# Shared expert's second layer with the weights stationary and 512 tokens moving, in a hybrid block kernel on one core

## The chip, the cores and the metric

The kernel runs on one core of a Trainium2 chip. The metric is the device time of one execution in microseconds (us), the median over runs. The core has a matrix engine (TensorE, PE; its weight loads are listed apart as PEld), VectorE (DVE), ScalarE (ACT), GpSimd (POOL), and a queue engine (SP, in the rows SPq) that here only issues transfers. They run in parallel, each through its own list of instructions in order, and wait for each other on semaphores.

## What is computed

Four layers act in turn on x, 4 batches of 512 tokens with 128 channels: attention, a mixture of experts, a scan layer with gates, and the mixture of experts again with the same weights. Each adds its result to x.

```python
x = x + attention(layernorm(x))
x = x + ffn(layernorm(x))
x = x + scan(layernorm(x))
x = x + ffn(layernorm(x))

# ffn
weights[token, e] = score of e if e is one of the token's two best of 8 experts, else 0
h = gelu(x @ W1[e].T + b1[e]);  eo = h @ W2[e].T + b2[e]        # each expert, 128 -> 512 -> 128
combined = sum over e of weights[:, e] * eo[e]
shared = gelu(x @ Ws1.T + bs1) @ Ws2.T + bs2                    # every token, 128 -> 512 -> 128
return shared + combined
```

The change is in the last line but one: the product with `Ws2` (the second layer of the shared expert), in both ffn layers (`r` = 0 and 1).

## The kernel before

x stays in SBUF as `x_all`, tokens on the partitions. Each ffn layer has two stages. The first goes batch by batch and I call it the *round* of a batch: normalize (`tokens` on DVE), turn the tokens on PE (`tokens_T`, line 1192), copy them on ACT (line 859), split them into two f16 parts on DVE (`tokens_split`, lines 1680 and 1681), gate scores on PE (`gates`, lines 1199 and 1202), the choice of experts on DVE (`choose`, `place`) with counts from PE (`ranks`, lines 1211 and 1213), the scatter of token rows to DRAM on POOL, and the shared expert. The second stage (`tiles`) then goes through 39 tiles of 128 rows, each with its expert's weights, and its results come back with `combine`.

The shared expert of a batch is: `shared_up` (line 1222) multiplies in 12 products of 512 tokens into four banks of PSUM; `shared_hidden` on ACT takes the GELU (line 875) and the high f16 part (line 884); `shared_low` on DVE takes the low f16 part (line 1759) in two halves; `shared_down` (line 1241) multiplies with the second layer's weights; `bias_outputs` (line 1250) multiplies the routing weights, turned, with the table of second-layer biases `b2`; `shared_add` on DVE adds both to `x_all` (line 1765 with the scale `down_back`, and line 1769). f32 products are split by PE in several records, f16 ones are not.

In the first ffn layer the four rounds of the shared expert follow each other (the code after `route_T(0, 0)`), with `map_tiles` of DVE, which works out the tiles, between batches 0 and 1; `result(b)` is `bias_outputs` and then `shared_down`. SP issues the first weights of `tiles` only when the last `shared_low` is done (`own_low_ready`). PE goes through 18 warming products (`stay_awake`, line 1173) before the first tile.

In the second ffn layer the rounds are woven into the scan layer, in a loop over `i` from 0 to 5: iteration `i` combines and starts the scan of batch `i`, ends the scan of batch `i - 1` and makes its tokens, and chooses and multiplies the shared expert of batch `i - 2`. Both happen together for `i` = 2, 3 and 4; `i` = 5 has the shared expert of batch 3 alone, and then come the tiles.

The order of work on each engine is written by hand; `bank_order` lists in which order PE gives out the eight PSUM banks, and must agree with it.

Of the kernel before, what the change touches and what calls it, by code (L numbers as in the profile page):

```python
# [14 lines left out]
P = 128  # L15
D = 128
B = 4
# [119 lines left out]
def bank_order():  # L137

    order = []

    def of_shared(r, b):
        return [("su", r, b, c) for c in range(C)]

    def of_tiles(r):
        for k in range(NT + LAG):
            if k < NT:
                yield ("tr", r, k)
            if 1 <= k <= NT:
                yield ("up", r, k - 1)
            if k >= LAG:  # L150
                yield ("dn", r, k - LAG)

    def of_result(b):
        return [("ba", 0, b), ("sd", 0, b)]

    def of_choice(b):
        return [("gr", 0, b), ("rt", 0, b)]

    order += [("gx", 0, 0), ("gx", 0, 1), ("gg", 0, 0), ("gx", 0, 2), ("gg", 0, 1), ("gg", 0, 2)] + of_choice(0)
    order += [("gx", 0, 3), ("gg", 0, 3), ("wa",), ("sw",)] + of_shared(0, 0) + of_choice(1) + of_result(0) + of_choice(2)  # L160
    order += of_shared(0, 1) + of_choice(3) + of_result(1)
    for b in range(2, B):
        order += of_shared(0, b) + of_result(b)
    order += of_tiles(0)
    for i in range(B + 2):
        if 1 <= i <= B:
            order += [("y", i - 1, 0), ("y", i - 1, 1)]
        if i < B:
            order += [("sx", i)]
        if i >= 2:  # L170
            order += [("gr", 1, i - 2)]
        if i < B:
            order += [("dt", i), ("xs", i, 0), ("xs", i, 1), ("xc", i, 0), ("xc", i, 1)]
        if i >= 2:
            order += of_shared(1, i - 2)
        if 1 <= i <= B:
            order += [("mo", i - 1)]
        if i >= 2:
            order += [("rt", 1, i - 2), ("sd", 1, i - 2), ("ba", 1, i - 2)]
        if 1 <= i <= B:  # L180
            order += [("gx", 1, i - 1), ("gg", 1, i - 1)]
    return order + list(of_tiles(1))


# [16 lines left out]
def hybrid_block_kernel(nc, x_in, wqkv_in, wo_in, bo_in, w1_in, b1_in, w2_in, b2_in, wg_in, gate_rows_in,  # L201
# [3 lines left out]
    with ExitStack() as ctx:  # L205
# [140 lines left out]
        xs = part(heads_arena, 6144, [2, 2, L])  # L346
        hid = part(arena, 0, [C, L])
        hid16 = part(arena, 2048, [2, C, L], F16)
        wt = part(arena, 0, [WT, WROW], F16)
        w1t = wt.rearrange("p n (w f) -> p n w f", w=2)  # L350
        yg = part(arena, 4096, [B, TT, 2, D])
# [120 lines left out]
        def routeT_of(r, b):  # L472
            return routeT4[:, b] if r == 0 else routeT[:]
# [291 lines left out]
        def _(act):  # L765
# [103 lines left out]
            def shared_hidden(r, b):  # L869
                g = r * B + b  # L870
                for c in range(C):
# [5 lines left out]
                    if c % 2 == 1:  # L877
                        act.wait_ge(bank_free[of], count_of(("su", r, b, c)))
                        act.wait_ge(bank_free[bank_of(("su", r, b, c - 1))], count_of(("su", r, b, c - 1)))
                        if g >= 1:  # L880
# [3 lines left out]
                        nc.scalar.activation(hid16[:, 0, two], hid[:, two], ACT.Identity,  # L884
                                             scale=hid_scale[:]).then_inc(own_high_ready, 1)

            def route_T(r, b):
                g = r * B + b
                of = take2(("rt", r, b))
                if r == 1 and b >= 1:  # L890
                    before = ("ba", r, b - 1)
                    act.wait_ge(bank_full[bank_of(before)], count_of(before))
                nc.scalar.copy(routeT_of(r, b), ps[0:X, of, :]).then_inc(bank_free[of], 1)
# [56 lines left out]
            scan_constants()  # L950
            shared_hidden(0, 0)
            route_T(0, 1)
            route_T(0, 2)
            shared_hidden(0, 1)
            route_T(0, 3)
            shared_hidden(0, 2)
            shared_hidden(0, 3)
            tiles(0)
            for i in range(B + 2):
                if i < B:  # L960
                    scan_first(i)
                if 1 <= i <= B:
                    scan_gates(i - 1)
                if i < B:
                    scan_projected(i)
                if i >= 2:
                    shared_hidden(1, i - 2)
                    route_T(1, i - 2)
                if 1 <= i <= B:
                    tokens_T(1, i - 1)  # L970
                    gates(1, i - 1)
# [3 lines left out]
        def _(pe):  # L975
# [255 lines left out]
                full(("rt", r, b), mm)  # L1231

            def shared_down(r, b):
                g = r * B + b
                to = give2(("sd", r, b))
                for c in range(C):
                    if c % 2 == 0:
                        pe.wait_ge(own_low_ready, g * 2 + c // 2 + 1)
                    for k, (w, v) in enumerate(PRODUCTS):
                        for t in range(TT):  # L1240
                            mm = pe.matmul(ps[:, to, t * D:(t + 1) * D], hid16[:, v, c, t * P:(t + 1) * P], w2[:, w, E, c, :],  # L1241
                                           start=(c == 0 and k == 0 and t == 0), stop=(c == C - 1 and k == 2),
                                           skip_group_check=True)
                full(("sd", r, b), mm)

            def bias_outputs(r, b):
                to = give2(("ba", r, b))
                read2(("rt", r, b))
                for t in range(TT):
                    mm = pe.matmul(ps[:, to, t * D:(t + 1) * D], routeT_of(r, b)[:, t * P:(t + 1) * P], b2[:], start=True, stop=True)  # L1250
                full(("ba", r, b), mm)

            def tiles(r):
# [107 lines left out]
                route_T(0, b)  # L1361

            def result(b):
                bias_outputs(0, b)
                shared_down(0, b)


            pe.wait_ge(q2T_ready, PAIRS)
# [33 lines left out]
            for i in range(B + 2):  # L1402
                if 1 <= i <= B:
                    scan_outputs(i - 1)
                if i < B:
                    scan_first(i)
                if i >= 2:
                    ranks(1, i - 2)
                if i < B:
                    scan_project(i)  # L1410
                if i >= 2:
                    shared_up(1, i - 2)
                if 1 <= i <= B:
                    scan_project_back(i - 1)
                if i >= 2:
                    route_T(1, i - 2)
                    shared_down(1, i - 2)
                    bias_outputs(1, i - 2)
                if 1 <= i <= B:
                    tokens_T(1, i - 1)  # L1420
                    gates(1, i - 1)
            tiles(1)

        @block.vector
        def _(dve):
# [335 lines left out]

            def shared_add(r, b):
                x_flat = x_all[:, b].rearrange("p t d -> p (t d)")
                of = take2(("sd", r, b))
                nc.vector.scalar_tensor_tensor(x_flat, ps[:, of, :], down_back[:], x_flat, ALU.mult,
                                               ALU.add).then_inc(bank_free[of], 1)
                dve.wait_ge(bank_free[of], count_of(("sd", r, b)))
                of = take2(("ba", r, b))
                nc.vector.tensor_tensor(x_flat, ps[:, of, :], x_flat, ALU.add).then_inc(bank_free[of], 1)
                dve.wait_ge(bank_free[of], count_of(("ba", r, b)))  # L1770
# [147 lines left out]
            for i in range(B + 2):  # L1918
# [19 lines left out]
                if 1 <= i <= B:  # L1938
                    scan_add(i - 1)
                    norm_stats(x_all[:, i - 1], post_link, X_SCALE)  # L1940
                if i >= 2:
                    shared_add(1, i - 2)
                if 1 <= i <= B:
                    tokens(1, i - 1)
                    tokens_split(1, i - 1)
            tiles(1)
            for b in range(B):
# [82 lines left out]
```

## Time and profile before

| | us |
|---|---|
| median of 3 runs | 678.8 (676.41 to 680.54) |
| profiled execution, device time | 676.86 |
| its span, first to last instruction | 675.0 |
| TensorE busy | 513.4 |
| VectorE busy | 500.4 |
| ScalarE busy | 336.7 |
| GpSimd busy | 275.6 |
| mean granted TensorE clock | 0.874 of full |

Busy times are totals over stages with different limits; which engine ends a stage is read from the order of time. The two stretches that matter here are 288 to 348 us (the shared expert's rounds of the first ffn layer, up to its first tile) and 480 to 582 us (iterations 2 to 5 of the loop).

### The profile page before, as it was taken

Reading aid. Unit: us, or ns where it says so; the run is one execution under the profiler, and the core shown is the slowest. Engines: PE = TensorE matmul, PEld = TensorE weight load, DVE = VectorE, ACT = ScalarE, POOL = GpSimd, SP = SyncE. Lnnn points to the kernel's source line nnn. Section 1 sums busy time; section 2 is a strip of 40 time slices with the busy share of each in tenths; the row PEclk is TensorE's granted clock in tenths of the full one; section 3 lists DMA queues with packets and bytes.
Section 4 is the critical chain, followed back from the end, with each engine's and each line's share of the span. In section 5 each row is a group of like instructions: output and inputs, shape, how many; then the busy total and the mean of one; then the engine's idle time right before and its main releaser. Section 6 shows DMA issues by size and latency. Waiting matters only on the chain. (4 is left out here: it accounts for less than half of the span.)

```text
span 675.0 us, 15184 instructions
## 1 busy us (share of the span) xinstructions
PE 513.4 (76%) x5474; PEld 363.6 (54%) x5474; DVE 500.4 (74%) x1405; ACT 336.7 (50%) x460; POOL 275.6 (41%) x292
## 2 busy tenths in 40 slices
PE   1478879787978896874869899885978676898970
PEld 1445546455645564752648788323444454687860
DVE  6788885877597888749347898378989677398965
ACT  1145554475657766243536787131526335287850
POOL 6007302901380003777205677211435165066760
PEclk9779897899899999566898999977879686899995
DMA  7999700000041000011046773400000000676816
GB/s 258 340 335 334 216 2 1 1 2 2 1 136 41 2 2 1 13 45 48 25 130 195 235 224 128 137 0 0 22 13 28 4 33 25 193 212 194 271 61 187
DMA packets 59502, 69.10 MB, mean 102 GB/s; under 512 B 7373, under 2 KB 46790, under 8 KB 59174
## 3 DMA queue, kind: packets, MB, share of 16 engines
q1 hardware_dynamic: 54886, 58.76, 28.0%
q0 software_dynamic: 4544, 9.38, 4.1%
q8 instruction: 45, 0.74, 0.4%
q14 instruction: 27, 0.22, 0.1%
HBM read 37.23 MB, written 30.88 MB: 101 GB/s over the span
## 5 line engine op out<-in xcount | busy, mean ns | idle before, releaser
L734 POOL DMA_INDIRECT y_dram<-arena,goes_to x78 | 93.5, 1199 | 86.2 <-DVE goes_to L1787 83.1
L1523 DVE TENSOR_REDUCE row_maxima<-ps 128x2 f32<-128x256 f32 (+3 forms) x128 | 98.3, 815 | 24.7 <-PE ps L1038 24.1
L779 ACT ACTIVATE probs<-ps 128x768 f32<-128x768 f32 (+1 forms) x96 | 82.6, 883 | 65.7 <-PE ps L1063 65.6
L592 POOL TENSOR_TENSOR rstd<-var_eps,minus_half 128x4 f32<-128x4 f32 x16 | 17.0, 1063 | 180.9 <-DVE var_eps L1460 180.9
L726 POOL DMA_INDIRECT rows_dram<-probs,idx x64 | 67.3, 1052 | 43.2 <-DVE idx L1723 25.8
L901 ACT ACTIVATE arena<-ps,up_back 128x512 f32<-128x512 f32 x78 | 53.6, 687 | 52.1 <-PE ps L1282 51.9
L1296 PE MATMUL ps<-w,probs 128*128 x312 | 61.2, 277 | 11.8 <-issue 7.0
L1282 PE MATMUL ps<-arena 128*128 128x128 f16 x936 | 66.1, 221 | 1.1 <-DMA arena<-weights_dram 1.0
L1282 PEld LDWEIGHTS ps<-arena 128*128 128x128 f16 x936 | 59.8, 99 | 11.5 <-DMA arena<-weights_dram 1.7
L1793 DVE SCALAR_TENSOR_TENSOR probs<-arena,hid_scale,probs 128x512 f16<-128x512 f32 x78 | 58.5, 750 | 3.8 <-ACT probs L906 3.7
L906 ACT ACTIVATE probs<-arena,hid_scale 128x512 f16<-128x512 f32 x78 | 56.3, 722 | 2.5
L1297 PE MATMUL ps<-w,probs 128*128 x312 | 56.8, 222 | 0.0
L1033 PE MATMUL ps<-heads_arena 48*128 48x128 bf16 (+3 forms) x256 | 39.0, 319 | 18.3 <-DVE row_maxima L1523 11.5
L1801 DVE TENSOR_REDUCE arena<-ps 128x128 f32<-128x256 f32 x78 | 33.1, 424 | 21.7 <-PE ps L1297 15.1
L1058 PE MATMUL ps<-q2T,heads_arena 50*128 50x512 bf16 (+3 forms) x256 | 39.6, 318 | 8.8 <-ACT probs L779 4.4
L1241 PE MATMUL ps<-w,arena 128*128 128x128 f16 x384 | 30.4, 252 | 20.8 <-DVE arena L1759 20.8
L1083 PE MATMUL ps<-probs,v_tok 128*32 128x256 f32 (+3 forms) x512 | 44.2, 466 | 2.5 <-ACT probs L779 2.5
L1241 PEld LDWEIGHTS ps<-w,arena 128*128 128x128 f16 x384 | 28.4, 115 | 23.0 <-issue 19.9
L1296 PEld LDWEIGHTS ps<-w,probs 128*128 128x128 f16 x312 | 30.9, 99 | 16.8 <-issue 13.7
L1173 PE MATMUL ps<-w,ident_f 128*128 128x512 f16 x120 | 34.4, 443 | 4.0 <-DVE x_all L1822 2.1
L1038 PE MATMUL ps<-mask_qk,neg_eye 64*128 64x128 bf16 x512 | 36.1, 227 | 0.0
L875 ACT ACTIVATE arena<-ps,b,up_back 128x512 f32<-128x512 f32 x32 | 23.4, 769 | 22.4 <-PE ps L1222 22.3
(245 smaller groups left out, 1166.0 us busy)
## 6 DMA issues: line engine op xcount, KB each, us to landing
arena<-weights_dram SPq DMA_DIRECT2D x78, 256.0 KB
rows_dram<-grids SPq DMA_DIRECT2D x2, 8840.0 KB, 44.1
qk_sb<-rows_dram SPq DMA_DIRECT2D x78, 65.0 KB
arena<-in_w SPq DMA_DIRECT2D x2, 2304.0 KB
arena<-y_dram SPq DMA_DIRECT2D x32, 128.0 KB, 2.7
weights_dram<-w SPq DMA_DIRECT2D x2, 1152.0 KB, 6.7
y_dram<-arena,goes_to POOLq DMA_INDIRECT x78
x_all<-in_x SPq DMA_DIRECT2D x4, 256.0 KB, 8.2
```

Source lines behind the costliest of these rows:

```text
L726: nc.gpsimd.indirect_dma_start(rows_dram[r].ap(), bass.IndirectOffsetOnAxis(ap=idx[:, r, b, t, k:k + 1], axis=0), xrow_words_of(r, b)[:, t ...
L734: nc.gpsimd.indirect_dma_start(y_dram.ap(), bass.IndirectOffsetOnAxis(ap=goes_to[:, n % YT:n % YT + 1], axis=0), y_t[:, n % YT, :], None). ...
L779: nc.scalar.activation(probs[:, n % 2, :, PROB_AT[u]:PROB_AT[u] + size], ps[:, of:of + 2, 0:size], ACT.Exp).then_inc(slot_free[slot_of(("T ...
L901: nc.scalar.activation(hid_t[:, n % HT, :], ps[:, of, :], ACT.Gelu, scale=up_back[:]).then_inc(bank_free[of], 1)
L906: nc.scalar.activation(hid16_t[:, n % HT, 0, :], hid_t[:, n % HT, :], ACT.Identity, scale=hid_scale[:]).then_inc(high_t_ready, 1)
L1083: mm = pe.matmul(ps[group:group + OW, PV_BANK, j * P:L], v_flat[:, at_v:at_v + OW], probs[:, n % 2, h, at[j]:at[j] + L - P * j], start=(p ...
L1241: mm = pe.matmul(ps[:, to, t * D:(t + 1) * D], hid16[:, v, c, t * P:(t + 1) * P], w2[:, w, E, c, :], start=(c == 0 and k == 0 and t == 0), ...
L1282: mm = pe.matmul(ps[:, to, c * P:(c + 1) * P], w1t[:, s % WT, w, c * P:(c + 1) * P], xgT[:, n % GT, v, :], start=False, stop=(v == 1), ski ...
L1296: pe.matmul(halves, hid16_t[:, n % HT, 0, c * P:(c + 1) * P], parts, start=(c == 0), stop=False, skip_group_check=True)
L1297: mm = pe.matmul(halves[:, 0, :], hid16_t[:, n % HT, 1, c * P:(c + 1) * P], parts[:, 0, :], start=False, stop=(c == C - 1), skip_group_che ...
L1523: ins = nc.vector.tensor_reduce(row_maxima[:, t, 2 * p:2 * p + 2], ps[:, of:of + 2, o:o + keys], AX.X, ALU.max)
L1793: nc.vector.scalar_tensor_tensor(hid16_t[:, n % HT, 1, :], hid_t[:, n % HT, :], hid_scale[:], hid16_t[:, n % HT, 0, :], ALU.mult, ALU.subt ...
```

## The change

The product of the shared expert's second layer is turned around: the weights are the stationary operand and stay for 512 moving tokens, so a batch has 12 products in place of 48. The result then has the channels on the partitions. A new step on ACT, `shared_back`, scales it with `down_back` and copies it to SBUF (`ownT`, a part of `heads_arena` that is free then). A new step on PE, `own_outputs`, first makes the four products of `bias_outputs` in a bank, then adds to the same bank four f32 products of `ownT` with the identity, which turn the result back. DVE's `shared_add` loses its scaled add and keeps the plain one. In the first ffn layer `shared_down` now comes before the bias products; in the loop `own_outputs` comes after `tokens_T` of the next batch and before its `gates`, and on DVE `tokens` comes before `shared_add`.

```diff
+            def shared_back(r, b):
+                g = r * B + b
+                of = take2(("sd", r, b))
+                if g >= 1:
+                    before = ("ba", (g - 1) // B, (g - 1) % B)
+                    act.wait_ge(bank_full[bank_of(before)], count_of(before))
+                nc.scalar.activation(ownT, ps[:, of, :], ACT.Identity, scale=down_back[:]).then_inc(bank_free[of], 1)
...
             route_T(0, 1)
+            shared_back(0, 0)
             route_T(0, 2)
             shared_hidden(0, 1)
             route_T(0, 3)
-            shared_hidden(0, 2)
-            shared_hidden(0, 3)
+            shared_back(0, 1)
+            for b in range(2, B):
+                shared_hidden(0, b)
+                shared_back(0, b)
...
                     shared_hidden(1, i - 2)
                     route_T(1, i - 2)
+                    shared_back(1, i - 2)
...
             def shared_down(r, b):
...
                     for k, (w, v) in enumerate(PRODUCTS):
-                        for t in range(TT):
-                            mm = pe.matmul(ps[:, to, t * D:(t + 1) * D], hid16[:, v, c, t * P:(t + 1) * P], w2[:, w, E, c, :],
-                                           start=(c == 0 and k == 0 and t == 0), stop=(c == C - 1 and k == 2),
-                                           skip_group_check=True)
+                        mm = pe.matmul(ps[:, to, :], w2[:, w, E, c, :], hid16[:, v, c, :], start=(c == 0 and k == 0),
+                                       stop=(c == C - 1 and k == 2))
                 full(("sd", r, b), mm)
 
-            def bias_outputs(r, b):
+            def own_outputs(r, b):
+
                 to = give2(("ba", r, b))
                 read2(("rt", r, b))
                 for t in range(TT):
-                    mm = pe.matmul(ps[:, to, t * D:(t + 1) * D], routeT_of(r, b)[:, t * P:(t + 1) * P], b2[:], start=True, stop=True)
+                    pe.matmul(ps[:, to, t * D:(t + 1) * D], routeT_of(r, b)[:, t * P:(t + 1) * P], b2[:], start=(t == 0), stop=False,
+                              skip_group_check=True)
+                read2(("sd", r, b))
+                for t in range(TT):
+                    mm = pe.matmul(ps[:, to, t * D:(t + 1) * D], ownT[:, t * P:(t + 1) * P], ident[:], start=False, stop=True,
+                                   skip_group_check=True)
                 full(("ba", r, b), mm)
...
             def result(b):
-                bias_outputs(0, b)
                 shared_down(0, b)
+                own_outputs(0, b)
...
                     shared_down(1, i - 2)
-                    bias_outputs(1, i - 2)
                 if 1 <= i <= B:
                     tokens_T(1, i - 1)
+                if i >= 2:
+                    own_outputs(1, i - 2)
+                if 1 <= i <= B:
                     gates(1, i - 1)
...
             def shared_add(r, b):
                 x_flat = x_all[:, b].rearrange("p t d -> p (t d)")
-                of = take2(("sd", r, b))
-                nc.vector.scalar_tensor_tensor(x_flat, ps[:, of, :], down_back[:], x_flat, ALU.mult,
-                                               ALU.add).then_inc(bank_free[of], 1)
-                dve.wait_ge(bank_free[of], count_of(("sd", r, b)))
                 of = take2(("ba", r, b))
...
                     norm_stats(x_all[:, i - 1], post_link, X_SCALE)
+                    tokens(1, i - 1)
                 if i >= 2:
                     shared_add(1, i - 2)
                 if 1 <= i <= B:
-                    tokens(1, i - 1)
                     tokens_split(1, i - 1)
```

On PE, this is the order from `shared_up` of batch 2 of the first ffn layer to the end of its rounds, before the change (`heads_arena,w` is `shared_up`, `b,q_tok` the bias products, `w,arena` `shared_down`, `w,ident_f` the warming products).

```order
L1222 MATMUL ps<-heads_arena,w 128x512 x12
L1250 MATMUL ps<-b,q_tok 128x128 x4
L1241 MATMUL ps<-w,arena 128x128 x48
L1222 MATMUL ps<-heads_arena,w 128x512 x12
L1250 MATMUL ps<-b,q_tok 128x128 x4
L1241 MATMUL ps<-w,arena 128x128 x48
L1173 MATMUL ps<-w,ident_f 128x512 x18
```

The same place after the change (line numbers move by 18; `arena,w` is `shared_down` and `ident,heads_arena` the turning back).

```order
L1240 MATMUL ps<-heads_arena,w 128x512 x12
L1259 MATMUL ps<-arena,w 128x512 x12
L1268 MATMUL ps<-b,q_tok 128x128 x4
L1272 MATMUL ps<-ident,heads_arena 128x128 x4
L1240 MATMUL ps<-heads_arena,w 128x512 x12
L1259 MATMUL ps<-arena,w 128x512 x12
L1268 MATMUL ps<-b,q_tok 128x128 x4
L1272 MATMUL ps<-ident,heads_arena 128x128 x4
L1191 MATMUL ps<-w,ident_f 128x512 x18
```

The bias products have moved from ahead of `shared_down` to behind it, with the turning back after them, and both stand ahead of the next batch's `shared_up`.

On PE in iteration 3 of the loop, before (from `route_T` of batch 1 to the scan outputs of batch 2; line 1192 is `tokens_T`, 1199 and 1202 the gates, 1347 the scan outputs).

```order
L1230 MATMUL ps<-ident,route 9x128 x4
L1241 MATMUL ps<-w,arena 128x128 x48
L1250 MATMUL ps<-b,routeT 128x128 x4
L1192 MATMUL ps<-ident,heads_arena 128x128 x4
L1199 MATMUL ps<-gate_rows,ones 128x32
L1202 MATMUL ps<-wg,heads_arena 128x8 x4
L1347 MATMUL ps<-k_tok,cm 128x512 x2
```

The same place after (1210 is `tokens_T`, 1217 and 1220 the gates).

```order
L1248 MATMUL ps<-ident,route 9x128 x4
L1259 MATMUL ps<-arena,w 128x512 x12
L1210 MATMUL ps<-ident,heads_arena 128x128 x4
L1268 MATMUL ps<-b,routeT 128x128 x4
L1272 MATMUL ps<-ident,heads_arena 128x128 x4
L1217 MATMUL ps<-gate_rows,ones 128x32
L1220 MATMUL ps<-wg,heads_arena 128x8 x4
L1370 MATMUL ps<-k_tok,cm 128x512 x2
```

Bias products and turning back now stand between `tokens_T` and the gates.

On DVE in the same iteration, before (1765 and 1769 are `shared_add`, 1466 `tokens`, 1680 and 1681 `tokens_split`, 1866 the start of `scan_y` of the next iteration).

```order
L1460 SCALAR_TENSOR_TENSOR var_eps<-sq_sum,mean_dif 128x4
L1765 SCALAR_TENSOR_TENSOR x_all<-ps,down_back,x_all 128x512
L1769 TENSOR_TENSOR x_all<-ps,x_all 128x512
L1466 TENSOR_SCALAR heads_arena<-x_all,mean,rstd 128x128 x4
L1680 CAST heads_arena<-heads_arena 128x512
L1681 TENSOR_TENSOR heads_arena<-heads_arena 128x512
L1866 SCALAR_TENSOR_TENSOR q_tok<-heads_arena,dv,ps 128x512 x2
```

The same place after.

```order
L1485 SCALAR_TENSOR_TENSOR var_eps<-sq_sum,mean_dif 128x4
L1491 TENSOR_SCALAR heads_arena<-x_all,mean,rstd 128x128 x4
L1790 TENSOR_TENSOR x_all<-ps,x_all 128x512
L1705 CAST heads_arena<-heads_arena 128x512
L1706 TENSOR_TENSOR heads_arena<-heads_arena 128x512
L1887 SCALAR_TENSOR_TENSOR q_tok<-heads_arena,dv,ps 128x512 x2
```

One instruction is gone, and the one that is left of `shared_add` stands between `tokens` and `tokens_split`.

## Rows read from the trace of the kernel before

**Rows 1.** The page: busy times and counts of instructions.

```profile
PE 513.4 (76%) x5474; PEld 363.6 (54%) x5474; DVE 500.4 (74%) x1405; ACT 336.7 (50%) x460; POOL 275.6 (41%) x292
```

**Rows 2.** Chain that ended last: start us, us, what.

```profile
531.27 1.80 PE ps L1202 x8
533.08 3.72 PE ps L1347 x4
...
558.29 1.82 PE ps L1202 x8
...
570.68 5.28 PE ps L1241 x48
...
577.40 3.99 PE ps L1173 x18
```

**Rows 3.** Timeline of PE, 298 to 348: start, us, [idle before <- releaser].

```profile
298.41 5.28 PE L1241 MATMUL ps<-w,arena 128*128 128x128 f16 x48 [3.48 <-DVE arena L1759]
303.48 0.23 PE L1211 MATMUL ps<-sel,counts 128*128 128x32 bf16 x1
...
319.61 4.96 PE L1241 MATMUL ps<-w,arena 128*128 128x128 f16 x48 [5.52 <-DVE arena L1759]
324.41 2.75 PE L1222 MATMUL ps<-heads_arena,w 128*128 128x512 f16 x12
327.09 1.15 PE L1250 MATMUL ps<-b,q_tok 9*128 9x128 f32 x8
...
331.77 1.51 PE L1241 MATMUL ps<-w,arena 128*128 128x128 f16 x24 [0.85 <-DVE arena L1759]
...
341.84 4.05 PE L1173 MATMUL ps<-w,ident_f 128*128 128x512 f16 x18
347.15 0.27 PE L1270 MATMUL ps<-ident_f,qk_sb 128*128 128x128 f16 x2 [1.26 <-DMA qk_sb<-rows_dram]
```

**Rows 4.** Timeline of DVE in the first ffn layer's rounds.

```profile
307.68 0.74 DVE L1765 SCALAR_TENSOR_TENSOR x_all<-ps,down_back,x_all 128x512 f32<-128x512 f32 x1
...
318.20 2.46 DVE L1759 SCALAR_TENSOR_TENSOR arena<-arena,hid_scale 128x1024 f16<-128x1024 f32 x2
```

**Rows 5.** Timeline of SP's queue: its first transfer for the tiles.

```profile
343.60 0.35 SPq L551 DMA_DIRECT2D arena<-weights_dram  x1
```

**Rows 6.** Timeline of PE, f32 products in three places.

```profile
275.10 2.06 PE L1107 MATMUL ps<-wo,attT 128*128 128x128 f32 x8
...
312.02 2.07 PE L1250 MATMUL ps<-b,q_tok 9*128 9x128 f32 x8
...
487.12 1.95 PE L1355 MATMUL ps<-rope_c,v_tok 128*128 128x128 f32 x16
```

**Rows 7.** Timeline of ACT: a scaled copy out of PSUM.

```profile
483.88 0.69 ACT L929 ACTIVATE probs<-ps,conv 128x512 f32<-128x512 f32 x1 [0.27 <-PE ps L1340]
```

**Rows 8.** Timeline of DVE in iteration 2 of the loop.

```profile
495.44 0.74 DVE L1765 SCALAR_TENSOR_TENSOR x_all<-ps,down_back,x_all 128x512 f32<-128x512 f32 x1
...
496.94 1.11 DVE L1466 TENSOR_SCALAR heads_arena<-x_all,mean,rstd 128x128 f32<-128x128 f32 x4
...
500.28 0.69 DVE L1681 TENSOR_TENSOR heads_arena<-heads_arena 128x512 f16<-128x512 f32 x1
```

**Rows 9.** Timeline of POOL in iteration 2.

```profile
495.60 1.04 POOL L592 TENSOR_TENSOR rstd<-var_eps,minus_half 128x4 f32<-128x4 f32 x1 [3.59 <-DVE var_eps L1460]
```

**Rows 10.** Timeline of PE in iteration 2.

```profile
497.43 1.13 PE L1192 MATMUL ps<-ident,heads_arena 128*128 128x128 f32 x4 [1.58 <-DVE heads_arena L1466]
499.29 0.60 PE L1199 MATMUL ps<-gate_rows,ones 2*128 2x32 f32 x2 [0.72 <-issue]
```

**Rows 11.** Windows of PE: stretch, its length, PE busy (records), granted clock, DMA share, GB/s.

```profile
276.00:280.00 4.00, 4.00 (x24) 0.50 0.00 0
...
325.00:330.00 5.00, 3.83 (x30) 1.00 0.08 27
...
499.00:500.00 1.00, 0.71 (x3) 0.50 0.00 0
```

More of the change, by code:

```diff
@@ L153, in of_result @@
     def of_result(b):
-        return [("ba", 0, b), ("sd", 0, b)]
+        return [("sd", 0, b), ("ba", 0, b)]
     def of_choice(b):
@@ L178, in bank_order @@
         if i >= 2:
-            order += [("rt", 1, i - 2), ("sd", 1, i - 2), ("ba", 1, i - 2)]
+            order += [("rt", 1, i - 2), ("sd", 1, i - 2)]
         if 1 <= i <= B:
-            order += [("gx", 1, i - 1), ("gg", 1, i - 1)]
+            order += [("gx", 1, i - 1)]
+        if i >= 2:
+            order += [("ba", 1, i - 2)]
+        if 1 <= i <= B:
+            order += [("gg", 1, i - 1)]
     return order + list(of_tiles(1))
@@ L348, in hybrid_block_kernel @@
         hid16 = part(arena, 2048, [2, C, L], F16)
+        ownT = heads_arena[:, 2304:2304 + L]
         wt = part(arena, 0, [WT, WROW], F16)
@@ L1417, in _ @@
                     shared_down(1, i - 2)
-                    bias_outputs(1, i - 2)
                 if 1 <= i <= B:
                     tokens_T(1, i - 1)
+                if i >= 2:
+                    own_outputs(1, i - 2)
+                if 1 <= i <= B:
                     gates(1, i - 1)
```

## The prediction

> **What bounds the kernel now.** I read the page first. PE and DVE are both busy for three quarters of the span [rows 1], so neither bounds the whole, and a total saved on either says nothing. The chain that ended last comes next: it passes through the code of this change in the loop, and by way of PE. It holds the gates and the scan outputs of iteration 3, the gates of iteration 4, then the last `shared_down` and the 18 warming products behind it [rows 2]. The chain does not reach back to the first ffn layer, so there I read the timelines. PE waits there for DVE's `shared_low` again and again (3.48, 5.52 and 0.85 us in the rows shown), and after each `shared_down` goes at once into the next thing (`ranks` at 303.48, `shared_up` at 324.41) [rows 3]. DVE runs from `place` of batch 2 to `shared_low` of batch 1 without idle time; `shared_add` of batch 0 lies in that stretch [rows 4]. SP issues the first weights at 343.60, after the last `shared_low` [rows 5], and PE's first tile waits 1.26 us for rows behind its warming products [rows 3]. So the first rounds are a ring of PE, ACT and DVE in which what PE does between `shared_down` and the next `shared_up` is on the path, and what it does between `shared_up` and `shared_down` is hidden in a wait.
>
> **The products themselves.** At full clock 24 narrow ones take 1.51, so 48 take 3.0; the 12 products of 512 in `shared_up` take 2.75 [rows 3]. At half clock 48 narrow ones take 5.28, 0.110 each, and 12 wide ones at four times that are 5.28 as well [rows 3]. I take a saving of 0.1 a batch, at most 0.25: the weight loads that go away were already hidden.
>
> The Trainium skill (TensorE: Matmul & The Clock Gate, Back-to-back issue gap) gives for streams of loads and products about 81 ns a product of 128 columns and about 131 ns of 512. By it 48 narrow would be 3.9 and 12 wide 1.6, a gain of 2.3 a batch. The trace disagrees on both sizes: 1.51 over 24 is 63 ns, 2.75 over 12 is 229 ns [rows 3].
>
> **The new and moved work on PE.** The trace shows no turning back by an ordinary f32 product; it is bounded by other f32 products of the same size: 8 of them (16 records) take 1.95 at full clock, so 4 take 1.0; 4 (8 records) take 2.06 at half clock [rows 6]. The bias products take 1.15 at full [rows 3] and 2.07 at half clock [rows 6]. So `own_outputs` is 2.1 at full and 4.1 at half clock. ACT's `shared_back` between them is like the scaled copy of 0.69 [rows 7]; with about 0.1 for the semaphore it ends inside the bias products (1.15), so it costs nothing. Ahead of PE's products it would cost 0.8 each time.
>
> **First ffn layer.** Clock full at 325 to 330 [rows 11], and about so from the end of each `shared_down`.
> - Batch 0: bias products leave the wait of 3.48 and go behind `shared_down`. `ranks` of batch 2 come 2.1 − 0.1 = 2.0 later. DVE waits for them, and passes it on, less the 0.77 from the start of its lost scaled add to the next (0.74 and a gap) [rows 4]: `shared_low` of batch 1 is 1.2 late.
> - Batch 1: another 2.0, so `shared_up` of batch 2 is 3.2 late. Batch 2: 2.1 (its second half waits for DVE, so a faster product saves nothing), so that of batch 3 is 5.3 late, and with it the last `shared_low` and SP's first weights.
> - Batch 3: PE ends 2.1 later still, 7.4 in all, less the 1.26 that it waited for rows: 6.1. Between the two starts, 5.3 and 6.1, I take **5.8**.
>
> **The loop.** The moved `tokens` gains little. DVE's `shared_add` ran from 495.44 [rows 8] while POOL made the root, ready at 496.64 [rows 9]; `tokens` began at 496.94 [rows 8], so it can begin 0.15 earlier. The lost DVE instruction was hidden there. On PE, `tokens_T` ends at 498.56, and the gates begin at 499.29, after 0.72 in which ACT copies [rows 10]; the bias products used to be done before that. The clock there is half [rows 11], so `own_outputs` costs 4.1.
> - Iteration 2 goes on through DVE: `tokens_T` ends at 498.4, `own_outputs` at 502.5, the plain add (0.7 and 0.1) at 503.3, the split (two instructions, 1.3 together without POOL beside them, an estimate from DVE's 0.69 for the second [rows 8]) at 504.6. It used to end at 500.28 + 0.69 = 500.97 [rows 8]. **+3.6.**
> - Iterations 3 and 4 go on through the gates [rows 2], and the gates wait for `own_outputs`: 4.1 − 0.72 − 0.15 = **3.2** each.
> - Iteration 5: `shared_down` (half clock, 5.28) less 0.1, bias products as before, and the turning back, 1.0, before the warming products. **+0.9.**
>
> Queued behind PE's wait for `shared_back` are the gates, and behind DVE's later wait for the bank of the biases `tokens_split` and the next `combine`; that is in the sums above. ACT gains eight instructions of 0.69 and no table load; it waits in each place anyway.
>
> **Sum.** 5.8 + 3.6 + 3.2 + 3.2 + 0.9 = 16.7. Both tile stages only start later. Against the profiled execution's 676.86 that is 693.6; it lies 1.9 under the median of the runs, and 678.8 + 16.7 is 695.5. I forecast 695.
>
> **Rivals.**
> - *The clock comes up in the loop* (chance 0.18). The half clock doubles `own_outputs` three times; at full clock 3 × 2.0 go, and I get 689. If the scan outputs of iteration 3 (3.72 at half clock [rows 2]) also ran at full, 687. For it: there is more PE work before the gates. Against it: at 276 to 280 PE was busy all the time, with gates, f32 products and counts, at clock 0.50 [rows 11, 6]. The Trainium skill (TensorE: Matmul & The Clock Gate, PE-mode transpose) says that work in transpose mode does not count as busy for the clock. By that rule the turning back, an ordinary product, counts where `tokens_T` does not, and this rival gains weight; the trace has no row that tells the two apart.
> - *The clock is half in the first rounds too* (0.08): 2.0 more for batches 0, 1, 2 and the last, 695 + 8 = 703. For it: batch 1's `shared_down` begins at half clock and its twelve wide products may end so. Against it: rows at 325 to 330 [rows 11].
> - *The tile stage swallows the first layer's delay* (0.07), because transfers and not PE set its start: 695 − 6 = 689. Against it: SP's first weights wait for the delayed `shared_low` too [rows 5].
> - *Wide products are much cheaper than those of `shared_up`* (0.03): at 2.3 a batch saved on four batches on the path, 686. The row of `shared_up` is nearly the same instruction and speaks against it.
> - *DVE is the limit and its relief is all that arrives* (0.05): 8 × 0.77 = 6.2 less, 672.6, **faster**. This needs `own_outputs` to be covered by PE's idle time, so that what it adds between `shared_down` and whoever waits is under 0.77. For it: DVE is busy 500.4 us [rows 1], and one instruction of the eight is on the path in batch 0 [rows 4]. Against it: the sums above, which put 2.0 to 4.1 in that place.
> - *Both effects cancel or neither arrives* (0.04): within 0.5%, about 679.
>
> The forecast itself has the rest, 0.55, with its own range 690 to 699.
>
> **Numbers.** Half a per cent, 3.4 us, is about what a measurement of this kernel can tell from no change. Slower: 0.55 + 0.18 + 0.08 + 0.07 + 0.03 = 0.91. Same 0.04, faster 0.05. The range takes in the clock rivals at 687 and some of the way to 703: 685 to 701.
>
> **What would show it.** Right: the wide products at 0.21 to 0.23 each at full clock; the turning back at 1.0 a batch, twice that in the loop; PE's `shared_up` of batch 3 about 5 us later behind `shared_low`; in the loop gates that begin behind `own_outputs`, some 4 us behind the end of `tokens_T`, with a granted clock of 0.50; DVE waiting for the bank of the biases between `tokens` and `tokens_split`. Wrong: a full clock from 498 to 505; PE waiting for `shared_back` behind the bias products; a first tile no later against the last `shared_down`. The forecast falls if the path leaves PE in the loop, for the sum adds a PE stretch four times.

## The result and the profile after

The changed kernel takes 691.6 us (median of 9 runs, 689.4 to 697.5) against 677.5 for the kernel before (10 runs). The ratio is 1.022, 95% interval 1.019 to 1.026: 14 us slower by the medians, 15 by the ratio. The forecast was 695, with 685 to 701 as its range. The profiled execution took 692.98, its span is 690.5, 15.5 over that of before.

PE in the first ffn layer's rounds, on its timeline (start, us, instruction, records, and in brackets the idle time before and what ended it):

```profile
298.30 5.07 PE L1259 MATMUL ps<-arena,w 128*128 128x512 f16 x12 [4.57 <-DVE arena L1784]
303.30 1.15 PE L1268 MATMUL ps<-b,q_tok 9*128 9x128 f32 x8
304.38 1.16 PE L1272 MATMUL ps<-ident,heads_arena 128*128 128x128 f32 x8
305.38 0.18 PE L1229 MATMUL ps<-sel,counts 128*128 128x32 bf16 x1
...
320.70 4.13 PE L1259 MATMUL ps<-arena,w 128*128 128x512 f16 x12 [7.95 <-DVE arena L1784]
...
326.83 2.75 PE L1240 MATMUL ps<-heads_arena,w 128*128 128x512 f16 x12
...
342.69 1.47 PE L1259 MATMUL ps<-arena,w 128*128 128x512 f16 x6 [2.26 <-DVE arena L1784]
345.04 2.74 PE L1259 MATMUL ps<-arena,w 128*128 128x512 f16 x6 [0.88 <-DVE arena L1784]
347.71 2.07 PE L1268 MATMUL ps<-b,q_tok 9*128 9x128 f32 x8
349.71 2.08 PE L1272 MATMUL ps<-ident,heads_arena 128*128 128x128 f32 x8
351.58 5.37 PE L1191 MATMUL ps<-w,ident_f 128*128 128x512 f16 x18
356.78 0.39 PE L1293 MATMUL ps<-ident_f,qk_sb 128*128 128x128 f16 x4
```

Read against [rows 3]: the six wide products at full clock take 1.47, the 24 narrow ones took 1.51. The bias products have left the wait ahead of `shared_down`, which grows (7.95 against 5.52 in batch 1), and stand behind it with the turning back. `ranks` goes from 303.48 to 305.38. The warming products begin 9.7 later, at 351.58 instead of 341.84, and the first tile 9.6 later, at 356.78. SP's first weights go out 4.5 later than in [rows 5]:

```profile
348.14 0.35 SPq L557 DMA_DIRECT2D arena<-weights_dram  x1
```

PE in the loop, iteration 2, and in iteration 5:

```profile
503.39 1.01 PE L1210 MATMUL ps<-ident,heads_arena 128*128 128x128 f32 x4 [2.45 <-DVE heads_arena L1491]
504.32 2.01 PE L1268 MATMUL ps<-b,routeT 9*128 9x128 f32 x8
506.26 2.08 PE L1272 MATMUL ps<-ident,heads_arena 128*128 128x128 f32 x8
508.27 0.63 PE L1217 MATMUL ps<-gate_rows,ones 2*128 2x32 f32 x2
508.83 1.88 PE L1220 MATMUL ps<-wg,heads_arena 128*128 128x8 f32 x8
510.63 3.78 PE L1370 MATMUL ps<-k_tok,cm 16*128 16x512 f32 x4
...
545.36 3.78 PE L1370 MATMUL ps<-k_tok,cm 16*128 16x512 f32 x4
...
586.29 4.43 PE L1259 MATMUL ps<-arena,w 128*128 128x512 f16 x12 [2.83 <-DVE arena L1784]
590.66 1.15 PE L1268 MATMUL ps<-b,routeT 9*128 9x128 f32 x8
591.74 1.16 PE L1272 MATMUL ps<-ident,heads_arena 128*128 128x128 f32 x8
```

Here `own_outputs` takes 4.1 between `tokens_T` and the gates, at the clock that the windows of PE show (stretch, its length, PE busy, granted clock, DMA share, GB/s):

```profile
345.00:352.00 7.00, 6.96 (x23) 0.50 0.18 59
...
498.00:505.00 7.00, 4.05 (x18) 0.96 0.03 10
504.40:514.30 9.90, 9.90 (x30) 0.50 0.01 2
```

The clock is full up to the end of `tokens_T` and half from the bias products to the scan outputs.

DVE waits for the turning back, between `tokens` and `tokens_split`, as its timeline shows in iteration 2:

```profile
508.38 0.69 DVE L1790 TENSOR_TENSOR x_all<-ps,x_all 128x512 f32<-128x512 f32 x1 [4.37 <-PE ps L1272]
509.56 0.69 DVE L1706 TENSOR_TENSOR heads_arena<-heads_arena 128x512 f16<-128x512 f32 x1
```

Setting the starts side by side shows where the delay was made:

| place | before | after | late by |
|---|---|---|---|
| first tile of the first ffn layer | 347.15 | 356.78 | 9.6 |
| `tokens_T` of iteration 2 | 497.43 | 503.39 | 6.0 |
| last step of `tokens_split` of iteration 2 | 500.28 | 509.56 | 9.3 |
| scan outputs of iteration 3 | 533.01 | 545.36 | 12.35 |
| last `shared_down` | 570.68 | 586.29 | 15.6 |
| last warming products | 577.33 | 592.73 | 15.4 |
| span | 675.0 | 690.5 | 15.5 |

### The profile page after: what moved, and what is told of

It is laid out like the page before. It is cut to its first block and busy times, and to the rows that moved or that the text cites. A ratio compares the mean times of both kernels' runs of the same rounds, so it can differ in the third digit from the quotient of the medians.

```text
span 690.5 us, 14733 instructions
## 1 busy us (share of the span) xinstructions
PE 529.1 (77%) x5250; PEld 359.2 (52%) x5250; DVE 492.7 (71%) x1397; ACT 342.1 (50%) x468; POOL 275.0 (40%) x292
## 5 line engine op out<-in xcount | busy, mean ns | idle before, releaser
L1051 PE MATMUL ps<-heads_arena 48*128 48x128 bf16 (+3 forms) x256 | 39.8, 325 | 17.3 <-DVE row_maxima L1548 11.5
L1259 PE MATMUL ps<-arena,w 128*128 128x512 f16 x96 | 29.4, 462 | 26.2 <-DVE arena L1784 26.2
L1081 PE MATMUL ps<-mask_kq,neg_eye 64*128 64x128 bf16 x512 | 34.8, 230 | 0.0
L1259 PEld LDWEIGHTS ps<-arena,w 128*128 128x128 f16 x96 | 10.1, 113 | 43.5 <-issue 33.8
```

Of the source, the lines that this page charges most:

```text
L1259: mm = pe.matmul(ps[:, to, :], w2[:, w, E, c, :], hid16[:, v, c, :], start=(c == 0 and k == 0), stop=(c == C - 1 and k == 2))
```

## The experiments

Each ratio is against the kernel before on the same chip, with its 95% interval; the changed kernel's is 1.0223. One per cent is 6.8 us. What an experiment gives back is the difference of two such ratios, so it is known to about half a per cent, 3 to 4 us.

One profiled execution is no measure of a whole kernel. In the fourteen profiled executions of this case the part ahead of the first `shared_up`, in which no code differs, took 283.3 to 291.6 us, and the last tile stage, the same in all too, 92.1 to 98.7. So I compare two stretches of the traces. The *rounds* go from the first `shared_up` (287.87 before, 288.08 after) to the first tile: 59.3 us before and 68.7 after. The *loop stretch* goes from the scan outputs of iteration 1 (470.05 and 476.24) to the first tile of the second ffn layer (581.23 and 596.62): 111.2 before and 120.4 after.

**Undo the place in the loop.** `own_outputs` goes ahead of `tokens_T`, and `bank_order` accordingly.

```diff
                     shared_down(1, i - 2)
+                    own_outputs(1, i - 2)
                 if 1 <= i <= B:
                     tokens_T(1, i - 1)
-                if i >= 2:
-                    own_outputs(1, i - 2)
-                if 1 <= i <= B:
                     gates(1, i - 1)
```

> The changed kernel with one thing undone: in the loop own_outputs stands before tokens_T again, where the bias products stood, instead of between tokens_T and the gates. Theory 1 (PE's stretch of 4.1 us between tokens_T and the gates is what iterations 2 to 4 cost, 9.6 us in the changed kernel's trace): it fits into PE's idle time before tokens_T at full clock, so 9 to 10 us go, 691.6 to about 682. Rival (the delay comes from DVE's later wait for the bank of the biases, or from the wide products and ACT's step, whatever PE's order): 688 to 692.

Measured: 681.5, ratio 1.005 (1.003 to 1.008). It gives back 1.7%, 11.5 us, which agrees within the intervals with the 9.6 that the table gives for the loop. In the trace the loop stretch takes 112.6, so 7.8 of its 9.2 are gone. PE's timeline:

```profile
503.16 1.15 PE L1264 MATMUL ps<-b,routeT 9*128 9x128 f32 x8
504.24 1.16 PE L1268 MATMUL ps<-ident,heads_arena 128*128 128x128 f32 x8
505.68 1.01 PE L1206 MATMUL ps<-ident,heads_arena 128*128 128x128 f32 x4 [0.28 <-DVE heads_arena L1485]
507.41 0.38 PE L1213 MATMUL ps<-gate_rows,ones 2*128 2x32 f32 x2 [0.72 <-issue]
507.71 1.06 PE L1216 MATMUL ps<-wg,heads_arena 128*128 128x8 f32 x8
508.70 2.30 PE L1366 MATMUL ps<-k_tok,cm 16*128 16x512 f32 x4
...
520.64 5.30 PE L1359 MATMUL ps<-heads_arena,rope_c 128*128 128x512 f32 x8
```

`own_outputs` now takes 2.1 and fills the idle time, and the gates behind it (1.06 against 1.88) and the scan outputs (2.30 against 3.78) ran at or near full clock in this iteration, faster than in the kernel before. But line 1359 in the next iteration took 5.30, and 3.70 in the changed kernel: the clock fell later.

**Move the first layer's work into the other wait.** `own_outputs` of a batch goes behind the next `shared_up`, and DVE's `shared_add` behind the next `shared_low`; the bank order follows.

```diff
             choice(1)
-            result(0)
+            shared_down(0, 0)
             choice(2)
             shared_up(0, 1)
+            own_outputs(0, 0)
             choice(3)
-            result(1)
+            shared_down(0, 1)
             for b in range(2, B):
                 shared_up(0, b)
-                result(b)
+                own_outputs(0, b - 1)
+                shared_down(0, b)
+            own_outputs(0, B - 1)
...
             tokens_split(0, 3)
-            shared_add(0, 0)
             experts_of(3)
             map_tiles(0)
             for b in range(1, B):
                 shared_low(0, b)
-                shared_add(0, b)
+                shared_add(0, b - 1)
+            shared_add(0, B - 1)
```

> The changed kernel, with own_outputs of a batch in the first ffn layer moved behind shared_up of the next batch, into PE's wait for shared_low; DVE adds it after that shared_low; the loop as changed. Theory 1 (the first rounds cost 6 us because own_outputs stands between shared_down and the next shared_up): the delay of shared_up of batch 3, 4.6 us, goes, and of 9.6 us at the first tile only the last own_outputs, 2 to 4 us, is left: 691.6 to 686 or 687. Rival (the tile stage swallows the first layer's delay): 690 to 692.

Measured: 686.8, ratio 1.011 (1.007 to 1.016): 1.1%, 7.5 us back. Most of the delay does reach the end, and the rival that the tile stage swallows all of it has fallen; the interval leaves a part open. In the trace the rounds take 57.4, less than the 59.3 before, and the loop stretch stays at 120.1. PE's timeline shows the round of batch 2 with almost no wait left:

```profile
328.12 1.15 PE L1269 MATMUL ps<-b,q_tok 9*128 9x128 f32 x8
329.20 1.16 PE L1273 MATMUL ps<-ident,heads_arena 128*128 128x128 f32 x8
330.44 1.46 PE L1260 MATMUL ps<-arena,w 128*128 128x512 f16 x6
```

**Leave out the turning back.** The four products of `ownT` with the identity are gone, and the last bias product closes the sum in their place; the output lacks the shared expert's part.

```diff
                 read2(("sd", r, b))
-                for t in range(TT):
-                    mm = pe.matmul(ps[:, to, t * D:(t + 1) * D], ownT[:, t * P:(t + 1) * P], ident[:], start=False, stop=True,
-                                   skip_group_check=True)
```

> The changed kernel without the four turning products (so the shared expert's part is missing from the output); ACT's step and the place of the bias products stay. Theory 1 (own_outputs is on PE's path, half of it the turning back): in the loop 3 times 2.05, at its end 1.0, in the first layer 3 times 1.0, so 9 to 10 us go: about 682. Rival (the moved bias products and the waits on ACT and DVE make the delay, the turning back fits beside them): 688 to 692.

Measured: 681.6, ratio 1.006 (1.003 to 1.010): 1.6%, 11 us back, for eight times four f32 products. So the turning back is over half of the delay. The remaining 0.6% was not taken apart. In the trace the loop stretch is back at 111.0, though the bias products still stand ahead of the gates, in part because the last `shared_down` ran at full clock (2.75 against 5.28 before). The rounds take 62.6, 3.3 more than before, with `shared_down` of batches 2 and 3 partly at half clock (4.51 and 4.44 us).

**The wide products alone.** The kernel before with only the product turned around; the result is added unturned, so the shared part is in the wrong layout.

```diff
-                        for t in range(TT):
-                            mm = pe.matmul(ps[:, to, t * D:(t + 1) * D], hid16[:, v, c, t * P:(t + 1) * P], w2[:, w, E, c, :],
...
+                        mm = pe.matmul(ps[:, to, :], w2[:, w, E, c, :], hid16[:, v, c, :], start=(c == 0 and k == 0),
...
```

> The kernel before with the wide products alone: 12 products of 512 per batch with the weights stationary, everything else as before (the result lies in the bank unturned and is added so). Theory 1 (a wide product costs as much as four narrow ones): 0 to 1 us gained, 677. Rival A (weight loads held the narrow ones back): 4 batches on the path times 2.3 us, about 668. Rival B (the wide form itself is slower or lowers the clock): 681 or more.

Measured: 678.8, ratio 1.001 (0.998 to 1.004). The form that gives the change its name is worth nothing that can be measured, and costs nothing. The 2.3 us a batch of rival A would have been a ratio of 0.986. The Trainium skill (TensorE: Matmul & The Clock Gate, Back-to-back issue gap) gives about 131 ns a product of 512 columns in a stream. This case's traces differ: six took 1.47 us, 245 ns each with the end of the last.

**The clock.** Ten products of 512 columns, results unused, keep PE busy ahead of `tokens_T` in the loop of the changed kernel.

```diff
                 to = give2(("gx", r, b))
+                if r == 1 and b >= 1:
+                    stay_awake(to, 10)
```

> The changed kernel with 10 products of 512 columns, results unused, in PE's idle time ahead of tokens_T in iterations 2 to 4 (2.2 us at full clock in a gap of 2.5). Theory 1 (the half clock doubles own_outputs there): if the clock stays full, own_outputs takes 2.1 in place of 4.1 and 5 to 7 us go, about 686. Rival (products with few rows or columns and transposes let the clock fall all the same within own_outputs, or full clock does not matter): 690 to 692.

Measured: 688.7, ratio 1.013 (1.008 to 1.017): 0.95%, 6.4 us back by adding work. In the trace the loop stretch takes 113.2, 7.2 less than in the changed kernel. On PE's timeline:

```profile
503.30 2.32 PE L1191 MATMUL ps<-w,ident_f 128*128 128x512 f16 x10
505.82 1.10 PE L1212 MATMUL ps<-ident,heads_arena 128*128 128x128 f32 x4 [0.20 <-DVE heads_arena L1493]
506.85 1.15 PE L1270 MATMUL ps<-b,routeT 9*128 9x128 f32 x8
507.93 1.16 PE L1274 MATMUL ps<-ident,heads_arena 128*128 128x128 f32 x8
509.35 1.27 PE L1222 MATMUL ps<-wg,heads_arena 128*128 128x8 f32 x8
510.55 3.78 PE L1372 MATMUL ps<-k_tok,cm 16*128 16x512 f32 x4
```

The two halves of `own_outputs` are at full clock, 2.3 in place of 4.1, and the clock falls only within the gates (1.27, between 1.06 and 1.88) and is half at the scan outputs.

**Both moves.**

> The changed kernel with both moves: own_outputs before tokens_T in the loop, and behind the next shared_up in the first ffn layer. Theory 1: what is left is the last own_outputs of each ffn layer, 1 to 4 us, against the DVE instruction saved in batch 0 and iteration 5, about 1: 676 to 680, with the kernel before at 677.5. Rival (some cost of the wide form or of ACT's step besides the place of own_outputs): 683 or more.

Measured: 677.3, ratio 0.994 (0.992 to 0.997). The two moves add up (1.7% and 1.1% off 1.022 make 0.994), and the changed kernel with its new work in other places is slightly faster than the kernel before. The trace does not show from where: its rounds take 57.2 and its loop stretch 112.5, together 0.7 less than before.

**Both moves, and a short filler**: three products ahead of `tokens_T` and three between it and the gates. The first three stand where the ten stood above; the others:

```diff
                 to = give2(("gg", r, b))
+                if r == 1 and b >= 1:
+                    stay_awake(to, 3)
                 read2(("gx", r, b))
```

> Both moves, and in iterations 2 to 4 three products of 512 columns ahead of tokens_T and three between it and the gates, where PE waits for ACT. If the clock stays full through the gates and the scan outputs, iteration 3 gains 1.9 us on the scan outputs and some on gates, so 2 to 4 us below the version with both moves, about 674. If it falls as before: no gain.

Measured: 673.4, ratio 0.990 (0.986 to 0.994), the fastest version. Its interval overlaps that of both moves alone. In the trace the clock did stay full through the gates and the scan outputs of iterations 2 and 3, and the loop stretch takes 108.2, 4.3 less than with both moves alone; the row of iteration 3:

```profile
528.11 1.98 PE L1371 MATMUL ps<-k_tok,cm 16*128 16x512 f32 x4
```

**The filler in the kernel before**, six products and three:

> The kernel before with 6 products of 512 columns ahead of tokens_T and three between it and the gates in iterations 2 to 4, the control for the filler: if the half clock costs the kernel before too, 2 to 4 us go (scan outputs of iteration 3 and 1.9 us of shared_up in iterations 4 and 5), about 674; if the clock falls all the same, 677 to 679.

Measured: 681.5, ratio 1.000 (0.997 to 1.004). The filler alone gains nothing there, though the gates ran at full clock in iterations 2 and 3 (1.06 each). Its iterations 2 and 3 on PE, the scan outputs of one and the products that follow in the next:

```profile
503.93 2.75 PE L1351 MATMUL ps<-k_tok,cm 16*128 16x512 f32 x4
...
516.37 4.82 PE L1344 MATMUL ps<-heads_arena,rope_c 128*128 128x512 f32 x8
```

The scan outputs took 2.75 where they had taken 3.78, but the clock fell later, and the eight records of line 1344, 3.70 in the kernel before, took 4.82. Here a stretch of half clock was moved, not removed. That does not explain the ratio: over the whole loop stretch this trace takes 108.5, 2.7 less than before, and the stages outside the rounds and the loop stretch, whose code is unchanged, took more (126.5 against 122.9 between the two, 96.7 against 93.8 behind). Why nothing of it is left in the measured time is open.

**Is it the DVE instruction that makes the fastest version fast?** A scaled add of the same size goes back on DVE, its result unused.

```diff
                 of = take2(("ba", r, b))
+                nc.vector.scalar_tensor_tensor(rope_s[:].rearrange("p t d -> p (t d)")[:, 512:1024], ps[:, of, :], down_back[:], x_flat,
+                                               ALU.mult, ALU.add)
```

> The fastest version so far (both moves and the filler, 673.4) with a scaled add of 512 columns from PSUM put back on DVE ahead of each shared_add, its result unused. If the DVE instruction that the change took away is what puts this version ahead of the kernel before with the same filler (ratio 0.990 against 1.000): it comes back to 677 to 679. If that instruction lies in waits (PE's turning back, POOL's root), the time stays at 672 to 675, and the gain has another place.

Measured: 673.6, ratio 0.993 (0.990 to 0.995). A small part at most, within the intervals: the instruction lies in waits, as the prediction had it for the loop of the changed kernel. The rounds take 57.3 in its trace against 56.6 without it, 0.7 for the one that the prediction had on the path in batch 0.

**Is it the order of `tokens` and `shared_add`?** The fastest version with that undone:

```diff
-                    tokens(1, i - 1)
                 if i >= 2:
                     shared_add(1, i - 2)
                 if 1 <= i <= B:
+                    tokens(1, i - 1)
                     tokens_split(1, i - 1)
```

> The fastest version so far with one more part of the change undone: in the loop DVE's shared_add stands before tokens again. own_outputs ends about when POOL's root is ready, so the add then delays tokens by up to 0.7 us in iterations 2 and 3 and not in 4, where the root is late: 674 to 676. If the root covers it: 673 to 674.

Measured: 676.8, ratio 0.997 (0.995 to 1.000), 0.8% slower than with it and just outside the 674 to 676 that I gave it. Its profiled execution does not show the difference: the rounds take 56.6 and the loop stretch 108.9, as in the fastest version (56.6, and 108.2 and 109.6 in its two traces). So the size and the cause stay open.

**All but the wide form.** The kernel before with the order of `tokens`, the short filler, and two of the moved adds of the first ffn layer. Batch 0's two adds stay, since otherwise PE would want their bank before DVE gives it free. The filler stands as in the fastest version and is not shown.

```diff
             for b in range(1, B):
                 shared_low(0, b)
-                shared_add(0, b)
+                if b >= 2:
+                    shared_add(0, b - 1)
+            shared_add(0, B - 1)
...
+                    tokens(1, i - 1)
                 if i >= 2:
                     shared_add(1, i - 2)
                 if 1 <= i <= B:
-                    tokens(1, i - 1)
                     tokens_split(1, i - 1)
```

> The kernel before, narrow products, scaled add on DVE and bias products where they were, with what else the fastest version has: tokens ahead of shared_add in the loop, the filler of 3 and 3 products, and shared_add of batches 1 and 2 of the first ffn layer behind the next shared_low (that of batch 0 must stay, its bank is wanted). If the wide form itself buys nothing: within 1 to 3 us of the fastest version, 674 to 676, the rest being batch 0's two adds, 1.5 us, on DVE's path. If wide products and turning back are what makes the fastest version fast: 677 to 680.

> The fastest version again, on the same chip as the narrow version with the same orders: 673 to 675 if its ratio of 0.990 holds.

Measured: 679.8, ratio 0.997 (0.994 to 1.001), and 673.5, ratio 0.989 (0.984 to 0.994), on the same chip. The fastest version holds, and what it has over this one is about 0.8%, 5 or 6 us. The narrow version was expected at 674 to 676 if the wide form buys nothing, and lies in the range of the rival. But it lacks more than the wide form: its bias products stand elsewhere, the scaled add is there, and batch 0's adds are not moved. PE's timeline of the narrow version at the first tile, `tokens_T` of iterations 2 and 3, and `ranks` of iterations 4 and 5:

```profile
348.40 0.27 PE L1274 MATMUL ps<-ident_f,qk_sb 128*128 128x128 f16 x2 [1.33 <-DMA qk_sb<-rows_dram]
...
501.27 1.10 PE L1194 MATMUL ps<-ident,heads_arena 128*128 128x128 f32 x4 [0.48 <-DVE heads_arena L1470]
...
532.75 1.09 PE L1194 MATMUL ps<-ident,heads_arena 128*128 128x128 f32 x4 [0.58 <-DVE heads_arena L1470]
...
542.88 0.18 PE L1215 MATMUL ps<-sel,counts 128*128 128x32 bf16 x1 [3.89 <-DVE sel L1704]
...
564.62 0.18 PE L1215 MATMUL ps<-sel,counts 128*128 128x32 bf16 x1 [1.95 <-DVE sel L1704]
```

And of the fastest version (its second measurement):

```profile
345.05 0.39 PE L1294 MATMUL ps<-ident_f,qk_sb 128*128 128x128 f16 x4
...
496.88 0.80 PE L1209 MATMUL ps<-ident,heads_arena 128*128 128x128 f32 x4
...
511.58 5.40 PE L1364 MATMUL ps<-heads_arena,rope_c 128*128 128x512 f32 x8
...
529.65 0.91 PE L1209 MATMUL ps<-ident,heads_arena 128*128 128x128 f32 x4
...
538.43 0.18 PE L1230 MATMUL ps<-sel,counts 128*128 128x32 bf16 x1 [3.90 <-DVE sel L1727]
...
558.81 0.19 PE L1230 MATMUL ps<-sel,counts 128*128 128x32 bf16 x1 [1.95 <-DVE sel L1727]
```

From `tokens_T` of iteration 2 to that of 3 the fastest version is 1.3 slower (32.8 against 31.5): its clock fell later too, on line 1364. It gains 1.35 up to the `ranks` of iteration 4 and 1.35 again to those of 5. Its first layer, from the first `shared_up` (290.57 and 288.45) to the first tile, is 1.2 shorter. Its last stretch before the tiles, with the turning back in it, is 1.9 longer (from 564.62 to 582.77 against 558.81 to 578.84). That is little in all, and the remaining difference of the two profiled executions lies outside the code that differs, 2.1 ahead of it, 1.0 between the first tile and iteration 2, and 6.3 in the last tile stage. So the fastest version's lead over the narrow one is measured, and its cause is open.

## Why the prediction was right, step by step

- **Wide products, a saving of 0.1 a batch.** Right: 1.47 for 1.51, and nothing to measure with them alone.
- **`own_outputs` 2.1 at full and 4.1 at half clock.** Right: 1.15 and 1.16, 2.0 and 2.1 in the loop. ACT's step was hidden behind the bias products, in the loop in the idle time ahead of `tokens_T`, and PE never waited for it.
- **Loop, 3.6 + 3.2 + 3.2.** Right: 9.3 − 6.0 = 3.3 in iteration 2, 12.35 − 9.3 = 3.1 in iteration 3, 15.6 − 12.35 = 3.3 in iteration 4. Both experiments on it agree within their intervals, the move (11.5 back, and 7.8 of 9.2 in the trace) and the filler (6.4 back, forecast in the first rival as 6).
- **Iteration 5, +0.9.** Off by 1.1: the last warming products were 0.2 less late than `shared_down` before them. The turning back added its 1.0, but the clock came up within `shared_down` (4.43, not 5.28) and the bias products ran at full (1.15 for 1.44). That is chance: in the traces of the experiments with wide products this `shared_down` took anything from 2.75 to 5.28.
- **First ffn layer, 5.8.** The sum came out, 6.0 at the loop, by other parts. `ranks` was late by 1.9 (2.0 forecast) and `shared_low` of batch 1 by 1.1 (1.2, against [rows 4] it began at 319.3). Batch 1's `shared_down` took less than forecast, so `shared_up` of batch 2 was 2.4 late and not 3.2. The last batch had the half clock of the second rival: the clock fell at 345, and `shared_down`'s second half, `own_outputs` and the warming products cost 1.3, 1.8 and 1.3 more. With the bias products gone from the wait, PE idled longer there (2.26 against 1.17 to 1.18). All three traces with these rounds (this one, `own_outputs` ahead of `tokens_T`, and the ten products) have the same 2.74; the six with `own_outputs` in the wait have 1.47. But batch 2 has the same wait of 2.26 and kept the full clock, so the longer wait alone does not account for it. The first tile was 9.6 late, and 3.6 of it were made up by iteration 2. The tile stage waits early on for weights, whose transfers began only 4.5 late; that this is why it made them up is my reading, which no run tested. The three traces with the late first tile all took 119.2 to 120.0 from it to the scan outputs of iteration 1, all others 122.1 to 126.5. So both rivals that I had kept apart happened in part and cancelled, and that the sum of this layer came out is luck.
- **The rival of a full clock in the loop** did not happen, and would have been worth what I gave it. One of my signs of being wrong, a full clock from 498 to 505, did appear to the letter (0.96), but only because the code stood 6 us later: at `own_outputs` it was 0.50. The turning back, which I had taken to speak for this rival, did not bring the clock up: it and all behind it to 514.3 ran at 0.50.
- **The whole.** The traces differ by 15.5 and the sum was 16.7. Of the 3.4 between 695 and the measured 691.6, 1.3 come from the kernel before, whose median was 677.5 over 10 runs and not 678.8.
- DVE's relief did not rule: put back in the fastest version, its instruction changed nothing that can be measured. The same work in another order does end slightly below the kernel before, for a cause that was not isolated.

## What to carry to other kernels

A product with stationary weights and 512 moving columns cost as much here as four of 128 whose weight loads were hidden (1.47 us for six, 1.51 for 24); what counts is the work that the turned layout makes necessary and the wait in which it can lie. Ask of every product on the matrix engine whether it stands ahead of the long wait of its round or behind it: the same 2 us cost nothing, 2 us or 4 us here. Where work was taken out of a wait, the clock fell behind it in one batch (2.74 for 1.47), so cost moved work at both clock levels.

## What the runs showed of the hardware

- Filling idle time with useless products made the changed kernel 6.4 us faster. In the kernel before the same kind of filler gained nothing that can be measured (ratio 1.000); there the clock fell later, on the products that open the next iteration (4.82 for 3.70).
- Four f32 products of 128x128 with the identity take 1.16 us at full and 2.08 at half clock, as four other f32 products do; four transposes of `tokens_T`'s kind take 0.60 at full clock when nothing holds them.
- PE can be busy for 9.90 of 9.90 us and stay at 0.50, as at 504.4 to 514.3 of the changed kernel, with bias products of 9 rows, the turning back, gates and products of 16 rows. The Trainium skill (TensorE: Matmul & The Clock Gate, PE-mode transpose) has it that transposes do not count as busy for the clock in the same way. There is no transpose in this stretch, and no run took transposes apart from the work beside them, so no run here shows it.
